# Two-layer graph attention: one matmul of 258 columns for the upper branch of the first layer

**Profiler page.** One profiled execution on the slowest core, in us unless ns is written; L12 is line 12 of the kernel. 1 busy time (PEld: TensorE's weight loads), 2 busy tenths in 40 slices (PEclk: granted clock), 3 DMA queues, 4 the chain that ended last, 5 costly groups with the idle time before them and its releaser, 6 DMA issues.

```text
span 2502.3 us, 104646 instructions
## 1 busy us (share of the span) xinstructions
PE 2329.9 (93%) x49481; PEld 2315.5 (93%) x49481; DVE 2235.3 (89%) x2243; ACT 2140.6 (86%) x1643; POOL 39.3 (2%) x25
## 2 busy tenths in 40 slices
PE   4999999999999998499999999999999999988986
PEld 4999999999999998399999999999999999988986
DVE  7999888888989797599999999999998999898896
ACT  5998888888888885399999989989998999888783
POOL 0000000000000000000000000000000000000000
PEclk7999999999999999799999999999999999999998
DMA  6999999999999995466766666667666765766653
GB/s 230 334 376 377 379 378 369 386 359 397 360 400 350 400 355 214 125 219 213 216 229 208 205 228 218 212 203 230 212 208 213 227 209 192 240 203 205 222 185 120
DMA packets 296301, 663.56 MB, mean 265 GB/s; under 512 B 59520, under 2 KB 93120, under 8 KB 261056
## 3 DMA queue, kind: packets, MB, share of 16 engines
q1 hardware_dynamic: 295872, 656.88, 73.7%
HBM read 578.03 MB, written 78.81 MB: 262 GB/s over the span
## 4 chain that ended last, share of the span: by engine, by line
PE 30%; ACT 11%; DVE 9%; issue 7%; DMA 0%; POOL 0%; POOLq 0%; DVEq 0%
PE l_bank L1110 16%; ACT l_mask L904 10%; PE l_bank L1107 9%; DVE l_mask L975 3%; DVE l_mask L984 3%; PE l_bank L1100 3%; PE l_bank L1103 2%; ACT l_values L915 0%; DVE l_stats L1025 0%; DVE l_sums L1002 0%; ACT l_low L924 0%; DVE l_rest L965 0%; DVE l_sums L1011 0%; DVE l_neg L992 0%; ACT l_values L910 0%
## 5 line engine op out<-in xcount | busy, mean ns | idle before, releaser
L904 ACT ACTIVATE l_mask<-l_s_rows,l_t_neg 128x2048 int8<-128x2048 f32 x640 | 1226.8, 1997 | 100.4 <-PE l_bank L1110 79.5
L1107 PE MATMUL l_bank<-l_values,l_edge 128*128 128x66 f16 x12288 | 1092.2, 192 | 55.3 <-DVE l_sums L1002 25.4
L1107 PEld LDWEIGHTS l_bank<-l_values,l_edge 128*128 128x128 fp8e4 x12288 | 1078.3, 97 | 48.7 <-DVE l_mask L984 42.4
L1110 PE MATMUL l_bank<-l_values,l_mask 128*128 128x132 f16 x12288 | 1094.7, 221 | 5.0 <-issue 4.9
L1110 PEld LDWEIGHTS l_bank<-l_values,l_mask 128*128 128x128 fp8e4 x12288 | 1081.5, 96 | 16.7 <-issue 16.6
L717 PE MATMUL l_bank<-l_values,l_mask 128*128 128x129 f16 x8192 | 931.2, 220 | 30.3 <-DVE l_neg L600 29.2
L717 PE MATMUL l_bank<-l_values,l_neg 128*128 128x129 f16 x8192 | 930.9, 220 | 0.0
L984 DVE SCALAR_TENSOR_TENSOR l_mask<-l_mask,l_edge 128x2048 int32<-128x2048 int32 x256 | 586.0, 2289 | 93.0 <-ACT l_mask L904 64.2
L717 PEld LDWEIGHTS l_bank<-l_values,l_mask 128*128 128x128 fp8e3 (+1 forms) x8192 | 632.9, 98 | 34.0 <-DVE l_neg L600 33.2
L504 ACT ACTIVATE l_mask<-l_s_rows,l_t_neg 128x1024 int8<-128x1024 f32 x512 | 546.0, 1138 | 108.8 <-PE l_bank L717 108.8
L717 PEld LDWEIGHTS l_bank<-l_values,l_neg 128*128 128x128 fp8e3 (+1 forms) x8192 | 633.7, 98 | 0.0
(11 more groups left out here) (82 smaller groups left out, 629.2 us busy)
## 6 DMA issues: line engine op xcount, KB each, us to landing
l_adj_sb<-adj SPq DMA_DIRECT2D x128, 2048.0 KB, 11.2
l_edge<-edge_bytes SPq DMA_DIRECT2D x256, 1024.0 KB, 5.3
edge_bytes<-l_next_edge SPq DMA_DIRECT2D x128, 512.0 KB, 6.6
l_s_rows<-score_rows SPq DMA_DIRECT2D x16, 1024.0 KB, 9.0
l_feat_t<-x_t SPq DMA_DIRECT2D x8, 512.0 KB, 6.6
l_s_rows<-score_rows SPq DMA_DIRECT2D x8, 512.0 KB, 12.9
l_x_sb<-x SPq DMA_DIRECT2D x8, 512.0 KB, 14.6
x<-l_x_sb SPq DMA_DIRECT2D x8, 512.0 KB, 13.3
```

The costliest lines, as they stand in the source:

```text
L904: last = nc.scalar.activation(tile_of(mask[g % MASKS], t), row_of(p), ACT.Sign, bias=bias_of(g, t), scale=-1.0)
L1107: nc.tensor.matmul(banks[b][:, below_at:below_at + C], lhs(edges), below, start=begin and within == 0, stop=False, skip_group_check=True)
L1110: last = nc.tensor.matmul(banks[b][:, above_at:below_at + C] .rearrange("p (k c) -> p k c", k=2), lhs(pos), both, start=False, stop=end, s ...
```

**Timings so far.**

| | before |
|---|---|
| median of 3 runs | 2506.64 us (2505.21 to 2509.88) |
| the profiled execution | 2504.05 us, span 2502.3 us |
| granted TensorE clock, mean | 0.976 |
| busy: TensorE, its weight loads | 2329.9 us (93%), 2315.5 us (93%) |
| busy: VectorE, ScalarE, GpSimd | 2235.3 us (89%), 2140.6 us (86%), 39.3 us (2%) |
| from 120 to 700 us (first layer): TensorE, VectorE, ScalarE | 575.26, 517.75 and 509.34 of 580 us |
| TensorE's matmuls of the first layer waiting for the lower mask (L600), whole span | 29.2 us |

**Task.**

```python
def _L0_gnn_ref(A, X, Ws, a):                 # N = 8192, D = 128, one head
    Wh = X @ Ws
    e = leaky_relu(Wh @ a[:d] + (Wh @ a[d:]).T, negative_slope=0.2)
    e = where(A > 0, e, -9e15)
    return softmax(e, axis=1) @ Wh

x = _layernorm(x + _L0_gnn_ref(adj, x, L0_gnn_Ws, L0_gnn_a))
x = _layernorm(x + _L1_gnn_ref(x, adj, ...))  # the same kind, four heads of 32 features
return x
```

**Modification.** For the upper branch, high and low halves of the values lie side by side (2 x 129 columns) and one matmul multiplies both by the upper mask, read in one fp8 format, into 258 columns of the bank. The lower branch keeps two matmuls in 129 columns. At the end of a pass ScalarE takes out of each bank the upper low half (scaled by 2^-9, into the storage of `rest`) and the lower sum; VectorE adds the upper high half to the low one, which frees the bank, and in a second loop, behind a wait for all eight, multiplies by the row's factor and adds the lower sum. The splitting of the values into halves, one operation for both branches before, is done for each branch. The second layer is as before.

```diff
@@ -59,15 +59,19 @@
         self.slab = strips * STRIP
         self.width = P // heads + 1
         self.part_cols = PARTS * self.width
-        self.part_stride = aligned(self.width) if heads == 1 else self.width
-        self.kind_stride = aligned(PARTS * self.part_stride)
-        self.kinds = 2
+        if heads == 1:
+            self.starts = [0, self.width, aligned(self.part_cols),
+                           aligned(self.part_cols) + aligned(self.width)]
+            self.row_stride = self.starts[3] + aligned(self.width)
+        else:
+            self.kind_stride = aligned(self.part_cols)
+            self.row_stride = 2 * self.kind_stride
         self.name = f"l{index}_"
 
     def allocate(self, nc, ctx, tiles):
         sb = lambda s, shape, dt: ctx.enter_context(nc.sbuf_tensor(self.name + s, shape, dt))
         S, H, W = self.sweeps, self.sweep_heads, self.width
-        self.values = sb("values", [P, S, tiles * H, self.kinds * self.kind_stride], FP16)
+        self.values = sb("values", [P, S, tiles * H, self.row_stride], FP16)
         self.t_neg = sb("t_neg", [P, S, tiles, H], FP32)
         self.factors = sb("factors", [P, S, tiles, H, 2], FP32)
         self.wgt = sb("wgt", [P, 2, S, tiles, H], FP32)
@@ -373,6 +377,7 @@
                 .rearrange("p (k t w) -> p k t w", k=2, w=W))
         rest = sb("rest", [P, 2, GT, W], FP32)
         low = sb("low", [P, IT, W], FP32)
+        fine = rest[:, :, :, :].rearrange("p k t w -> p (k t) w")[:, 0:IT, :]
         total = sb("total", [P, IT, W], FP32)
         x_sb = sb("x_sb", [P, IT, P], FP32)
         lone = sb("lone", [P, IT], FP32)
@@ -393,6 +398,7 @@
         above_ready, pos_ready, neg_ready = sem("above_ready"), sem("pos_ready"), sem("neg_ready")
         block_used, bank_done = sem("block_used"), sem("bank_done")
         low_out, bank_out = sem("low_out"), sem("bank_out")
+        total_ready = sem("total_ready")
         full_ready, high_ready = sem("full_ready"), sem("high_ready")
         rest_ready, split_ready = sem("rest_ready"), sem("split_ready")
         x_in, y_ready, y_stored = sem("x_in"), sem("y_ready"), sem("y_stored")
@@ -419,13 +425,15 @@
         def group(q):
             return slice(q * GT, (q + 1) * GT)
 
-        def parts(q, part):
-
-            return (L.values[:, 0, group(q), :]
-                    .rearrange("p t (k q w) -> p k t q w", k=2, q=PARTS)[:, :, :, part, 0:W])
-
-        def bank_sums(i, branch):
-            return banks[i][:, branch * W:(branch + 1) * W]
+        def part(q, branch, half):
+            begin = L.starts[branch * PARTS + half]
+            return L.values[:, 0, group(q), begin:begin + W]
+
+        def above_sums(i, half):
+            return banks[i][:, half * W:(half + 1) * W]
+
+        def below_sums(i):
+            return banks[i][:, 2 * W:3 * W]
 
         @block.sync
         def _(sp):
@@ -515,12 +523,14 @@
 
             def high(q):
                 act.wait_ge(full_ready, q + 1)
-                nc.scalar.activation(parts(q, 0), full[:, :, :, :],
+                nc.scalar.activation(part(q, 0, 0), full[:, 0, :, :], ACT.Copy)
+                nc.scalar.activation(part(q, 1, 0), full[:, 1, :, :],
                                      ACT.Copy).then_inc(high_ready, 1)
 
             def lift(q):
                 act.wait_ge(rest_ready, q + 1)
-                nc.scalar.activation(parts(q, 1), rest[:, :, :, :], ACT.Copy,
+                nc.scalar.activation(part(q, 0, 1), rest[:, 0, :, :], ACT.Copy, scale=FINE_LIFT)
+                nc.scalar.activation(part(q, 1, 1), rest[:, 1, :, :], ACT.Copy,
                                      scale=FINE_LIFT).then_inc(split_ready, 1)
 
             def take_low(p):
@@ -529,7 +539,9 @@
                         act.wait_ge(bank_done, p * (IT - 1) + i + 1)
                     else:
                         act.wait_ge(block_used, (p + 1) * nb)
-                    nc.scalar.activation(low[:, i, :], bank_sums(i, 1), ACT.Copy,
+                    nc.scalar.activation(fine[:, i, :], above_sums(i, 1), ACT.Copy,
+                                         scale=1.0 / FINE_LIFT)
+                    nc.scalar.activation(low[:, i, :], below_sums(i), ACT.Copy,
                                          scale=L.factors[:, 0, p * IT + i, 0, 1:2]
                                          ).then_inc(low_out, 1)
 
@@ -573,7 +585,9 @@
                 dve.wait_ge(high_ready, q + 1)
                 if q:
                     dve.wait_ge(split_ready, q)
-                nc.vector.tensor_tensor(rest[:, :, :, :], full[:, :, :, :], parts(q, 0),
+                nc.vector.tensor_tensor(rest[:, 0, :, :], full[:, 0, :, :], part(q, 0, 0),
+                                        ALU.subtract)
+                nc.vector.tensor_tensor(rest[:, 1, :, :], full[:, 1, :, :], part(q, 1, 0),
                                         ALU.subtract).then_inc(rest_ready, 1)
 
             def find_edges(g):
@@ -615,13 +629,18 @@
                     dve.wait_ge(spread_ready, p)
                 for i in range(IT):
                     dve.wait_ge(low_out, p * IT + i + 1)
-                    nc.vector.scalar_tensor_tensor(total[:, i, :], bank_sums(i, 0),
-                                                   L.factors[:, 0, p * IT + i, 0, 0:1],
-                                                   low[:, i, :], ALU.mult,
-                                                   ALU.add).then_inc(bank_out, 1)
+                    last = nc.vector.tensor_tensor(fine[:, i, :], above_sums(i, 0), fine[:, i, :],
+                                                   ALU.add)
+                    last.then_inc(bank_out, 1)
+                dve.wait_ge(bank_out, (p + 1) * IT)
+                for i in range(IT):
+                    last = nc.vector.scalar_tensor_tensor(
+                        total[:, i, :], fine[:, i, :], L.factors[:, 0, p * IT + i, 0, 0:1],
+                        low[:, i, :], ALU.mult, ALU.add)
+                last.then_inc(total_ready, 1)
 
             def add_lone(p):
-                dve.wait_ge(bank_out, (p + 1) * IT)
+                dve.wait_ge(total_ready, p + 1)
                 link(nc.vector.tensor_scalar(lone[:, :], total[:, :, d], 0.0, None, ALU.is_equal))
                 for i in range(IT):
                     last = nc.vector.scalar_tensor_tensor(total[:, i, :], L.all_sum[:, :],
@@ -711,14 +730,16 @@
                         j = c * JB + t
                         at = ((i // (STRIP // P)) * JB + t) * STRIP + i % (STRIP // P) * P
                         begin, end = j == 0, j == tiles - 1
-                        for branch, m in enumerate((pos, other)):
-                            for part, kind in enumerate((FP8_FINE, FP8_WIDE)):
-                                column = branch * L.kind_stride + part * L.part_stride
-                                last = nc.tensor.matmul(
-                                    bank_sums(i, branch), m[:, at:at + P].bitcast(kind),
-                                    L.values[:, 0, j, column:column + W],
-                                    start=begin and branch == 0 and part == 0,
-                                    stop=end and part == 1, skip_group_check=True)
+                        tile = L.values[:, 0, j, :]
+                        nc.tensor.matmul(banks[i][:, 0:2 * W], pos[:, at:at + P].bitcast(FP8_FINE),
+                                         tile[:, 0:2 * W], start=begin, stop=end,
+                                         skip_group_check=True)
+                        for half, kind in enumerate((FP8_FINE, FP8_WIDE)):
+                            column = L.starts[PARTS + half]
+                            last = nc.tensor.matmul(
+                                below_sums(i), other[:, at:at + P].bitcast(kind),
+                                tile[:, column:column + W], start=False,
+                                stop=end and half == 1, skip_group_check=True)
                     if i == IT - 1:
                         last.then_inc(block_used, 1)
                     elif c == nb - 1:
```

**Predicted.** The prediction took TensorE to set the first layer's pace, with VectorE late at the boundaries. Seven boundaries at +3.0 us (+21), the last pass's 2.2 less 1.4 and nothing for the first pass made about +22: 2528 us, range 2511 to 2537.

**After the run.** New time over old: 1.0071, so slower.

The changed kernel takes 2527.33 us (median of five runs, 2521.08 to 2528.84) against 2507.27 us (five runs, 2505.21 to 2510.18): a ratio of 1.0071, 95% interval 1.0054 to 1.0088. It is slower by 20 us. The profiled executions have spans of 2527.1 and 2502.3 us.

A forecast was written before the change was run, and what follows sets the result against it.

The forecast's parts named there:

- TensorE sets the pace in the first layer, and one matmul fewer a tile saves 3 to 5 ns: First layer: TensorE limits; 96 matmuls stream as many columns, 32 fewer, saving 0.10 to 0.15 us a block.
- Sixteen evictions by ScalarE end 2.1 us later than eight: At the boundaries between passes: ScalarE's sixteen evictions end some 2.1 us later, where eight took 2.15 us.
- VectorE's second loop adds 2.2 us, because it begins only behind the last bank: At the boundaries: VectorE's second loop of eight adds 2.2 us, so its masks resume 4.3 us late.
- VectorE has no room at the new pass's fifth block, so all of the delay reaches it: Fifth block's lower mask was done at 557.2 us, TensorE asked at 557.1; the block now starts at about 561.5.
- Each boundary nets +3.0 us: Each of seven boundaries: +4.4 us of delay less 1.4 us saved over twelve blocks, seven giving +21 us.
- The first pass changes nothing: First pass, where VectorE has the splitting as well: nothing was counted.
- At the end of the last pass the second loop costs 2.2 us, less 1.4 saved: Last pass, with no block behind it: the second loop adds 2.2 us at its end, against about 1.4 saved.
- The strongest way to the other side: At the boundaries: masks already made absorb VectorE's delay, 112 blocks keep 0.12 us each, about 2495 us; faster had chance 0.10.

**Why the prediction was close, and which of its steps missed.**

The main cause of the 20 us: at each of seven boundaries between passes, where the eight banks are emptied, VectorE gets back to its masks 3.5 us later than before. Its lead over TensorE there was 2.3 us at the new pass's second block and nothing at the fifth, so TensorE now waits 3.3 us a boundary at these four blocks, and the fifth block's mask comes 3.4 us later; the cheaper matmuls of the twelve blocks from there on give back about 1.3 us. The rest is the second loop at the end of the last pass (2.2 us) and the first pass (1.7 us). Three numbers show the cause. The new boundary work alone, with the old matmuls, took the kernel from 2508 to 2534 us. The wide matmul with the old boundary work took it to 2501 us. All operations of the change, with VectorE's finishing steps moved to later blocks, took 2498 us.

The prediction was 2528 us (2511 to 2537) and slower; measured were 2527.3 us. Its steps, one by one:

- *TensorE sets the pace in the first layer, and one matmul fewer a tile saves 3 to 5 ns.* Held. Banks finish 0.907 us apart before and 0.893 after, which is 3.3 ns for each matmul that is gone and 0.107 us a block (0.12 was used). The bounds of 3 and 5 ns were loose: the forecast's two rows (56.6 ns for 129 columns, 89.1 ns for a pair of 66 and 132) solve to about 4.7 ns a matmul, one nanosecond more or less on that pair moves it by 2, and the lower bound of 3 is not worked out from them. The Trainium skill, page "TensorE: Matmul & The Clock Gate", section "Wait — 56ns, not 53.3ns?", gives each matmul a fixed cost of about 2.5 ns beside its columns. The trace is near it, with 3.3 ns at a granted clock of 1.00 in both stretches.
- *Sixteen evictions by ScalarE end 2.1 us later than eight.* The direction held, the size did not: the last eviction ended 0.96 us behind the end of the pass before and 2.39 after, so 1.4 us later. This was the term that was mis-sized. The extra evictions had been priced like the old ones, at a quarter of a microsecond each; they start 0.16 us ahead of the next operation (535.26, 535.42), the others 0.25.
- *VectorE's second loop adds 2.2 us, because it begins only behind the last bank.* Held: it starts at 539.11 us, the masks at 541.22. It is the larger part of the loss: with the sixteen evictions but no second loop the kernel took 2509.2 us, equal to the one before.
- *VectorE has no room at the new pass's fifth block, so all of the delay reaches it.* Held, with one thing that the forecast left out: TensorE stops at the second, third and fourth block already (1.15, 0.96 and 0.51 us, then 0.73 at the fifth), because the delay is longer than the lead at each of them. Before, the fifth block's lower mask was ready 29.1 us behind the end of the old pass, and four blocks of 7.25 us last 29.0: no lead at all. After, it was ready at 32.5, while four blocks of 7.15 last 28.6.
- *Each boundary nets +3.0 us.* It was 2.2, mostly by the evictions that were priced too high.
- *The first pass changes nothing.* This term, put at nothing, missed by 1.7 us. There VectorE, not TensorE, sets the pace, with the splitting of the values beside its masks; the subtraction split in two, and the waits on ScalarE's split copies, cost 0.15 us in each group of two blocks (64.04 - 48.07 = 15.97 us before, 64.91 - 48.79 = 16.12 after, between two upper masks), about 1 us in the pass. With the old matmuls and the old splitting but the new boundary work, the first boundary's loop on VectorE started at 178.49 us, as in the kernel before (178.45; 180.19 in the changed one). The other 0.7 us is there when the first matmul starts (51.62, 52.34); most of it, 0.57 us, stands already ahead of the first subtraction, where VectorE waits for the first adjacency load (40.73, 41.30), and what made that wait longer is not shown.
- *At the end of the last pass the second loop costs 2.2 us, less 1.4 saved.* The 1.4 us had been counted already in the seventh boundary; the subtraction was wrong. The last pass with its end lost 4.3 us, which is one boundary and the second loop.

So the nearness of 2528 to 2527.3 is in part luck, by terms that cancel: seven boundaries forecast 0.8 us too high each, the first pass 1.7 too low, the end 1.4 too low. What decided the sign was the reading that VectorE had no lead at the fifth block, and the runs bear that out.

The strongest way to the other side that the prediction named, masks made ahead that absorb the delay, with some 2495 us, is what the kernel does once the finishing steps stand later: 2498 us. In the order of the change the lead was smaller than the delay at the second block and gone at the fifth.

**What to carry to other kernels.**

An engine that is 89% busy can still be the one that stops TensorE, at the place where its spare time is already spent: count its lead block by block behind a boundary, not by its share of the span. Work that frees a buffer belongs at the boundary; work that only finishes the old result belongs later, one step at a time into blocks that have slack. The Trainium skill, page "Perfetto Trace Analysis", section "Optimization Strategies", says to optimise the engines that block the critical path when the matmul engine stands idle waiting for them; here it took no cheaper operation to do so, only another order, and the same operations took 2498 instead of 2527 us.

**What the runs showed of the hardware that was not expected.**

- ScalarE's evictions of 128x129 from PSUM do not all take the same slot: with a constant scale the next operation starts 0.16 us later, with a scale per row 0.25 us. Their recorded durations grow along the row of sixteen, 0.26 to 0.37 us and 0.35 to 0.47 us, while pairs keep starting 0.41 us apart; the starts, not the durations, tell the price.
- A loop of eight on VectorE with operands of 128x129 lasts 2.2 us from SBUF (L637), and here its whole length was paid, 17.6 us over the layer for eight such loops, seven of them followed by a block that was waited for. With the loop and the finishing steps in later blocks no such wait was left.
